# A state-space mixer: both units of a pair of x transposed by VectorE and a trip through DRAM, one of them multiplied by GpSimd

## The diff under test

`by_blocks` now holds for both units of a pair, except units 12 to 15 of the last group, which keep TensorE's transpose. VectorE transposes the even unit in quarter 4j+6 and the odd one in 4j+8 (before, the odd one in 4j+7). GpSimd multiplies the even unit by dt in quarter 4j+9, VectorE the odd one in 4j+12 as before. Each unit has its store and four loads; both use one `x_blocks` and one `x_rows`. The loads of the output weights stand one turn (two tiles) later in SyncE's program.

```diff
--- before.py
+++ after.py
@@ -135,7 +135,7 @@
 
 def by_blocks(g, u):
 
-    return u % 2 == 1 and not (g == G - 1 and u >= ALONE)
+    return not (g == G - 1 and u >= ALONE)
 
 
 OUT_QUARTERS = list(range(20, 48)) + [48, 50, 52, 54]
@@ -757,6 +757,7 @@
         s_parked = sem("s_parked")
         s_rows = sem("s_rows")
         s_xdt = sem("s_xdt")
+        s_pxdt = sem("s_pxdt")
         s_y = sem("s_y")
         s_dx = sem("s_dx")
         s_g = sem("s_g")
@@ -807,12 +808,6 @@
 
             return bs[:, lo:hi] if j % 3 == 2 else xs[:, j % 3, lo:hi]
 
-        def xt_done(g, u):
-
-            if g == G - 1 and u >= ALONE:
-                return g * J + ALONE // 2 + u - ALONE + 1
-            return g * J + u // 2 + 1
-
         def z_tokens(j, lo, hi):
 
             return cs[:, lo:hi] if j % 3 == 2 else zs[:, j % 3, lo:hi]
@@ -843,22 +838,26 @@
                 def load_tables(g):
 
                     wait(sp, s_exp, g * 2 * UNITS)
-                    wait(sp, s_xdt, g * UNITS)
+                    wait(sp, s_xdt, g * J)
+                    wait(sp, s_pxdt, g * J)
                     sp.dma_start(tok_g[:, :, :].rearrange("p a h -> p (a h)"), tables[g]).then_inc(s_tab, 16)
 
-                def park(g, j):
-
-                    sp.wait_ge(s_turn, g * J + j + 1)
-                    sp.dma_start(parked[j % 2], x_blocks[:, :, :, :].rearrange("p b c i -> p (b c i)")
+                def park(g, u):
+
+                    sp.wait_ge(s_turn, g * UNITS + u + 1)
+                    sp.dma_start(parked[u % 2], x_blocks[:, :, :, :].rearrange("p b c i -> p (b c i)")
                                  ).then_inc(s_parked, 16)
 
-                def load_x(g, j):
-
-                    sp.wait_ge(s_parked, 16 * (g * J + j + 1))
-                    wait(sp, s_xdt, g * UNITS + 2 * j)
+                def load_x(g, u):
+
+                    sp.wait_ge(s_parked, 16 * (g * UNITS + u + 1))
+                    if u % 2:
+                        sp.wait_ge(s_pxdt, g * J + u // 2 + 1)
+                    else:
+                        wait(sp, s_xdt, g * J + u // 2)
                     for b in range(4):
                         sp.dma_start(x_rows[b * SQ:(b + 1) * SQ, :, :, :].rearrange("k a c i -> k a (c i)"),
-                                     parked[j % 2].rearrange("(a k) (b r) -> b k a r", a=4, b=4)[b]
+                                     parked[u % 2].rearrange("(a k) (b r) -> b k a r", a=4, b=4)[b]
                                      ).then_inc(s_rows, 16)
 
                 def x_tile(a, first):
@@ -872,9 +871,6 @@
                 def group(g, late):
 
                     for a in range(TILES):
-                        at = x_tile(a, 8)
-                        if at and (late or not at[0]) and by_blocks(g - at[0], 2 * at[1] + 1):
-                            load_x(g - at[0], at[1])
                         if a == 6:
                             load_tables(g)
                         if a >= 6:
@@ -883,19 +879,26 @@
                             load_rows(g - 1, a + 12)
                         if late or a >= 4:
                             load_tile(g, a)
+                        at = x_tile(a, 8)
+                        if at and (late or not at[0]) and by_blocks(g - at[0], 2 * at[1]):
+                            load_x(g - at[0], 2 * at[1] + 1)
+                        at = x_tile(a, 6)
+                        if at and (late or not at[0]) and by_blocks(g - at[0], 2 * at[1]):
+                            park(g - at[0], 2 * at[1])
                         at = x_tile(a, 7)
-                        if at and (late or not at[0]) and by_blocks(g - at[0], 2 * at[1] + 1):
-                            park(g - at[0], at[1])
-                        if a in (6, 10, 14):
-                            load_out(g, (a - 6) // 4)
-                        if a == 0 and late:
+                        if at and (late or not at[0]) and by_blocks(g - at[0], 2 * at[1]):
+                            park(g - at[0], 2 * at[1] + 1)
+                            load_x(g - at[0], 2 * at[1])
+                        if a in (8, 12, 16):
+                            load_out(g, (a - 8) // 4)
+                        if a == 2 and late:
                             load_out(g - 1, 3)
 
                 group(0, False)
                 for g in range(1, G):
                     group(g, True)
-                load_x(G - 1, ALONE // 2 - 1)
                 load_rows(G - 1, 12)
+                load_x(G - 1, ALONE - 1)
                 load_rows(G - 1, 13)
                 load_out(G - 1, 3)
                 load_rows(G - 1, 14)
@@ -921,7 +924,11 @@
 
                 def y_of(g, units):
 
-                    pe.wait_ge(s_xdt, g * UNITS + units[-1] + 1)
+                    if by_blocks(g, units[0]):
+                        pe.wait_ge(s_pxdt, g * J + units[0] // 2 + 1)
+                        pe.wait_ge(s_xdt, g * J + units[0] // 2 + 1)
+                    else:
+                        pe.wait_ge(s_xdt, g * J + units[0] - ALONE // 2 + 1)
                     if units[0] == 0:
                         wait(pe, s_mean, g)
                     wait(pe, s_g, g * UNITS + units[-1] - 1)
@@ -942,10 +949,8 @@
                 def transpose_x(g, u):
                     j, n = u // 2, u % 2
                     pe.wait_ge(s_silu, g * CONVS + 4 + 2 * j + n + 1)
-                    if u == 0:
-                        wait(pe, s_g, g * UNITS)
-                    else:
-                        pe.wait_ge(s_xdt, g * UNITS + u)
+                    pe.wait_ge(s_xdt, g * J + u - ALONE // 2)
+                    pe.wait_ge(s_g, (G - 1) * UNITS)
                     for c in range(4):
                         a = n * HT + c * P
                         mm = pe.transpose(ps[:, BANK_X, c * P:(c + 1) * P], x_tokens(j, a, a + P), ident[:, :])
@@ -1021,7 +1026,7 @@
                     if o in (18, 19, 20):
                         pe.wait_ge(s_pfree, G * QUARTERS + o - 20)
                     if o == 21:
-                        pe.wait_ge(s_xdt, G * UNITS)
+                        pe.wait_ge(s_xdt, g * J + UNITS - ALONE // 2)
                     if o == 23:
                         pe.wait_ge(s_g, G * UNITS)
                     if o in (22, 29, 30):
@@ -1257,25 +1262,24 @@
                                              scalar=1.0, in1=ps[:, t % 3, :], op0=ALU.add,
                                              op1=ALU.mult).then_inc(s_pfree, 1)
 
-                def turn(g, j):
-
-                    dve.wait_ge(s_silu, g * CONVS + 6 + 2 * j)
-                    wait(dve, s_parked, 16 * (g * J + j))
+                def turn(g, u):
+                    j, n = u // 2, u % 2
+                    dve.wait_ge(s_silu, g * CONVS + 4 + u + 1)
+                    wait(dve, s_parked, 16 * (g * UNITS + u))
                     dve.transpose(x_blocks[:, :, :, :].rearrange("p b c i -> p c b i"),
-                                  x_tokens(j, HT, T).rearrange("p (c b k) -> p c b k", c=4, b=4)
+                                  x_tokens(j, n * HT, (n + 1) * HT).rearrange("p (c b k) -> p c b k", c=4, b=4)
                                   ).then_inc(s_turn, 1)
 
                 def times_dt(g, u):
                     j, n = u // 2, u % 2
-                    if u == 0:
+                    if by_blocks(g, u):
                         dve.wait_ge(s_tab, 16 * (g + 1))
-                    if by_blocks(g, u):
-                        dve.wait_ge(s_rows, 64 * (g * J + j + 1))
+                        dve.wait_ge(s_rows, 64 * (g * UNITS + u + 1))
                         wait(dve, s_y, g * UNITS + u - 1)
                         to = xdt[:, n, :, :, :].rearrange("p c e (d i) -> p c (e d) i", d=2)
                         of = x_rows[:, :, :, :].rearrange("p a c i -> p c a i")
                     else:
-                        dve.wait_ge(s_xt, xt_done(g, u))
+                        dve.wait_ge(s_xt, u - ALONE + 1)
                         to = xdt[:, n, :, :, :]
                         of = ps[:, BANK_X, :].rearrange("p (c e f) -> p c e f", c=4, e=2)
                     dve.tensor_tensor(to, of, dt_g[:, 4 * n:4 * n + 4, 2 * j:2 * j + 2].unsqueeze(3)
@@ -1341,8 +1345,11 @@
                 def group(g, late):
                     for t in range(QUARTERS):
                         at = member_at(t, 10, 2)
-                        if at and (late or not at[0]):
+                        if at and (late or not at[0]) and (at[1] % 2 or not by_blocks(g - at[0], at[1])):
                             times_dt(g - at[0], at[1])
+                        at = member_at(t, 6, 2)
+                        if at and (late or not at[0]) and by_blocks(g - at[0], at[1]):
+                            turn(g - at[0], at[1])
                         at = gate_at(g, t)
                         if at and (late or not at[0]):
                             gate_y(g - at[0], at[1])
@@ -1352,9 +1359,6 @@
                             other_taps(g, t)
```

(16 more changed lines are left out.)

## The program it belongs to

```python
xn = layernorm(x)                                  # 4 x 256 tokens x 512
proj = einsum('bsd,ed->bse', xn, in_proj_w)        # gate z, hBC, dt
hBC = silu(causal_conv4(hBC))                      # per channel, along the tokens
hs, Bm, Cm = split(hBC)                            # 128 heads x 64, 8 groups x 128 twice
dt = softplus(dt + dt_bias)
xch = hs * dt[..., None]                           # by token and head
Y = chunked_scan(Cm, Bm, decays(dt, A), xch) + hs * D
g = Y * silu(z)
out = rmsnorm_by_group(g) * norm_w @ out_proj_w.T
return x + out + ternary_ffn(xn)
```

## Baseline

| | |
|---|---|
| median of 3 | 1596.61 us (1596.05 to 1600.23) |
| the profiled execution | 1597.16 us, span 1595.4 us |
| busy: TensorE, its weight loads | 1564.7 us (98%), 1234.8 us (77%) |
| VectorE, ScalarE, GpSimd | 1322.1 (83%), 1176.4 (74%), 1067.2 us (67%) |
| granted TensorE clock, mean | 0.999 |
| DMA | 172.45 MB, mean 108 GB/s |
| shares of the chain that ended last | TensorE 61%, VectorE 9%, ScalarE 7%, DMA 6%, GpSimd 3% |

### Profiler output for the unedited kernel

One profiled execution on the slowest core, in us unless ns is written; L12 is line 12 of the kernel. 1 busy time (PEld: TensorE's weight loads), 2 busy tenths in 40 slices (PEclk: granted clock), 3 DMA queues, 4 the chain that ended last, 5 costly groups with the idle time before them and its releaser, 6 DMA issues.

```text
span 1595.4 us, 24890 instructions
## 1 busy us (share of the span) xinstructions
PE 1564.7 (98%) x8188; PEld 1234.8 (77%) x8188; DVE 1322.1 (83%) x1835; ACT 1176.4 (74%) x2878; POOL 1067.2 (67%) x686
## 2 busy tenths in 40 slices
PE   6999999999999999999999999999999999999998
PEld 5678777778777877777777877787777877777776
DVE  7972777788988898888988898888988898888986
ACT  5412598868888588868887688858887688858885
POOL 0910278866877577866877577757876577756777
PEclk9999999999999999999999999999999999999999
DMA  7000244433333333332333433322343333333331
GB/s 285 1 27 34 93 121 129 124 94 93 120 120 107 111 120 120 120 95 83 120 120 107 124 118 120 121 90 89 119 126 111 117 108 120 120 93 104 120 113 67
DMA packets 112256, 172.45 MB, mean 108 GB/s; under 512 B 10400, under 2 KB 44192, under 8 KB 112128
## 3 DMA queue, kind: packets, MB, share of 16 engines
q1 hardware_dynamic: 112128, 170.87, 34.1%
HBM read 150.64 MB, written 20.19 MB: 107 GB/s over the span
## 4 chain that ended last, share of the span: by engine, by line
PE 61%; DVE 9%; ACT 7%; DMA 6%; POOL 3%; issue 2%; SPq 2%; DVEq 0%; ACTq 0%
PE ps L917 34%; PE ps L978 5%; PE ps L980 5%; PE ps L979 5%; PE ps L933 5%; DMA parked<-x_blocks 3%; DMA c_row<-decays 2%; PE ps L937 2%; DVE cv L1217 2%; ACT dec L1120 2%; DVE wo_lo L1309 2%; PE ps L951 1%; DVE xdt L1281 1%; PE ps L961 1%; POOL dec L1463 1%
## 5 line engine op out<-in xcount | busy, mean ns | idle before, releaser
L1463 POOL TENSOR_TENSOR dec<-dec,cb 128x768 f32<-128x768 f32 x256 | 488.1, 1907 | 221.9 <-ACT dec L1130 220.9
L1217 DVE SCALAR_TENSOR_TENSOR cv<-ps,par,cv 128x510 f32<-128x510 f32 (+2 forms) x456 | 339.6, 745 | 121.6 <-ACT cv L1104 110.8
L917 PE MATMUL ps<-xn_hi,w_hi 128*128 128x512 f32 x1152 | 323.6, 402 | 4.7 <-POOL w_lo L1453 3.5
L1120 ACT ACTIVATE dec<-c_row,tok_g 128x128 f32<-128x128 f32 x1024 | 325.4, 392 | 0.0
L917 PE MATMUL ps<-xn_lo,w_hi 128*128 128x512 f32 x1152 | 316.7, 397 | 0.0
L917 PE MATMUL ps<-xn_hi,w_lo 128*128 128x512 f32 x1152 | 316.1, 396 | 0.0
L917 PEld LDWEIGHTS ps<-xn_hi,w_lo 128*128 128x128 f32 x1152 | 217.2, 189 | 52.6
L917 PEld LDWEIGHTS ps<-xn_lo,w_hi 128*128 128x128 f32 x1152 | 216.5, 188 | 52.9
L917 PEld LDWEIGHTS ps<-xn_hi,w_hi 128*128 128x128 f32 x1152 | 209.1, 188 | 49.6 <-POOL w_lo L1453 6.3
L1453 POOL TENSOR_TENSOR w_lo<-w_raw,w_hi 128x512 fp32r<-128x512 f32 x142 | 187.3, 1319 | 39.8 <-ACT w_hi L1077 39.8
L1472 POOL TENSOR_TENSOR g_lo<-zs,g_hi 128x512 fp32r<-128x512 f32 x94 | 142.5, 1516 | 105.1 <-ACT g_hi L1141 105.1
(11 more groups left out here) (160 smaller groups left out, 2532.9 us busy)
## 6 DMA issues: line engine op xcount, KB each, us to landing
c_row<-decays SPq DMA_DIRECT2D x128, 512.0 KB, 4.2
w_raw<-w_in SPq DMA_DIRECT2D x145, 260.0 KB, 3.5
wo_raw<-w_out SPq DMA_DIRECT2D x32, 513.0 KB, 3.8
parked<-x_blocks SPq DMA_DIRECT2D x62, 256.0 KB, 3.4
x_rows<-parked SPq DMA_DIRECT2D x248, 64.0 KB, 2.0
raw_g<-w_gate SPq DMA_DIRECT2D x4, 688.0 KB, 10.4
raw_u<-w_up SPq DMA_DIRECT2D x4, 688.0 KB, 14.7
raw_d<-w_down SPq DMA_DIRECT2D x3, 768.0 KB, 18.0
```

Source lines behind the costliest of these rows:

```text
L917: mm = pe.matmul(ps[:, t % 3, :], w[:, tile % 2, k, :], v[:, k, n * HT:(n + 1) * HT], start=(w is w_hi and v is xn_hi and k == 0), stop=(w ...
L1120: down = act.activation(dec[:, d, 2 * b + e, 2 * z, :], c_row[:, u % 2, e, c:c + P], ACT.Relu, bias=c_g[:, t, h:h + 1], scale=-1.0)
L1217: tap = dve.scalar_tensor_tensor(out=cur, in0=taps_view(ps[:, t % 3, :], 0, S - d), scalar=par[:, tile, 3 - d:4 - d], in1=cur, op0=ALU.mul ...
L1463: pool.tensor_tensor(v, v, cb[:, 2 * n + b, :, :].rearrange("p c l -> p (c l)") .unsqueeze(1).to_broadcast([P, 2, 3 * P]), ALU.mult).then_ ...
```

## Timing with the edit

New time over old: 1.0119, so slower.

The change made the kernel slower: 1615.8 us median (1614.17 to 1619.94) against 1597.3 us (1596.05 to 1600.23), a ratio of 1.0119 with a 95% interval of 1.0103 to 1.0135. 1567 us had been forecast, with a range of 1555 to 1588 us.

What follows compares the result with a forecast made beforehand. The prediction took TensorE to bound the steady stages: 1596.6 us less 39 us of transposes plus about 9 us lost to order gives 1567 us, range 1555 to 1588 us.

Steps and rivals of the forecast that it cites:

- TensorE is the bound: TensorE, steady stages: busy 98% of the span, waiting for almost nothing; the change takes 62 of its transposes of x off.
- What a unit is worth: TensorE's four transposes per unit: 0.59 to 0.65 us, so 37 to 40 us less work, the ceiling of the gain.
- VectorE pays nothing net: VectorE, each pair: loses a multiplication out of PSUM (0.68 us), gains a block transpose (0.71 us).
- GpSimd has room: GpSimd: 67% busy, idles over 50 of 200 us; gains a 1.36 us multiplication per pair, 84 us in all.
- the queue no longer stands still over a stored block: Queue, between storing and reloading one block: the wait of 5.85 us of landing, on the chain, goes away.
- the term for order: Low weights' 1.6 us slack mostly used by GpSimd's further 1.36 us, VectorE less idle, queue wait gone: loss about 9 us.
- The way to the other side: GpSimd's longer pass or row wait makes low weights 1 us late every pair: +25 us, 1621 us; slower given 0.13.

## Review

### Why the prediction was wrong

The main cause of the slowdown is one load in each of the eight groups: the first 513 KB of output weights are asked for too late. The change moved it two tiles later in SyncE's ordered program, where four reloads of rows and a store are issued ahead of it, so that it goes out 2.8 to 3.5 us behind the load of input weights, which waits for GpSimd's low weights. ScalarE stands 2.3 to 5.4 us for it in each group (31.5 us in nine waits); its decays, then GpSimd's product, multiplication and low weights slip one after the other, and TensorE stands 22.0 us in eight waits of 1.8 to 3.9 us. With this one load sent two tiles earlier and all else as changed, the kernel took 1591.62 us: 24.2 us less than changed, and 0.42% faster than before (ratio 0.9958, 0.9942 to 0.9975).

The prediction, point by point:

- That TensorE is the bound and sheds the transposes of 62 units was right. What a unit is worth was mis-sized: 0.59 to 0.65 us, 37 to 40 us in all. With the transposes doubled in the kernel before, a unit's four cost 0.24 us of the time. The traces show in part why taking them away gives less than their length. From the end of y to the end of the next projection it took 0.59 + 2.82 = 3.41 us with them; without them the projection behind y takes 3.00 us instead of 2.82, so 0.41 us comes back. The chain of the changed kernel (start, us, what):

```profile
291.19 0.22 PE ps L944 x4
291.41 3.00 PE ps L920 x12
```

  So the gain was 62 x 0.24 to 0.41 = 15 to 25 us, not 39. This is an estimate: the lower price is that of transposes added, the upper that of one place.
- That VectorE pays nothing net was nearly right: its count of instructions is the same, its busy time grew by 25 us. Its 62 multiplications out of SBUF, where both inputs (rows and the table of dt) lie there, took 0.82 to 2.34 us. Those out of PSUM, with only the table in SBUF, took 0.677 to 0.692 us, and before the change all 66 of them 0.675 to 0.692 us, most beside a busy GpSimd. The Trainium skill, "SBUF — State Buffer", section "Who interferes with whom", says that a VectorE instruction with two SBUF inputs contends with a GpSimd instruction that reads SBUF, and one with a single SBUF input does not; this trace agrees with that split.
- That GpSimd has room was true of its share (67%, now 71%; its busy time grew by 84 us, as forecast) and false of the stretch that matters. Its multiplication took 1.05 us in the median, less than the 1.36 us forecast, but it stands ahead of the low weights, and GpSimd stood 22.7 us in all right before it, where it waits for the rows. With the multiplication cut to an eighth the kernel took 14.1 us less. That is the second cause.
- That the queue no longer stands still over a stored block was right: 224 us of such waits became 2.6 us. It was booked as a help only; what the second store and four more reloads of each pair put ahead of other loads in the same program was not looked at.
- The step that failed is the term for order, 9 us. It weighed GpSimd and VectorE and left out the third part of the change, the later loads of output weights. With a gain of 15 to 25 us and a kernel 18.5 us slower, the losses come to about 33 to 44 us, an estimate. The traces show 30 us more of TensorE's matmuls standing for low weights (33.2 us against 3.5), 22.0 us of it at that one place, and a slower clock around the long stands (about 10 us by the granted clock of the windows, against 2 before). These overlap in part, so this is a rough count, not a full account.
- The way to the other side that was named, 1621 us, lies 5 us from the measured time, by luck. It had the right victim, the low weights, and the wrong rhythm: not 1 us in every pair, but 1.8 to 3.9 us once a group, behind a load that it did not mention.

The later loads are not a mistake by themselves. Made later alone, in the kernel before, they changed nothing (1597.4 against 1597.49 us), as nothing was issued between them and the input weights. Put back whole in the changed kernel they cost 87 us more (1702.39 us), since the queue then stood 256 us for VectorE with both units' stores and reloads behind it. What worked was the first load of a group early and the other three late; other mixtures were not tried. When VectorE did the even multiplication too, the kernel took 1680.36 us; why all of 65 us came of that was not settled, beyond its 37.9 us of idle time ahead of these multiplications.

### What to carry to other kernels

In an ordered queue program, a transfer goes out only after every wait and every issue ahead of it. For each transfer that you move, or put others in front of, add these up and compare with the time at which its consumer takes it: here six transfers ahead instead of one (input weights, four reloads, a store), at some 0.4 us each, made the difference, together with 1.3 us by which the wait in front ended later. Move it for the iterations where its own wait would block the queue and leave it where its buffer is long free. And price work taken off a pipelined engine by what follows starts sooner, not by its length: here part of the saving was lost to a slower start of the next stream.

### What the runs showed of the hardware

- Four 128-column transposes took 0.59 us on the chain behind y, eight took 1.02 us, and doubling them in 66 units moved the time by 15.9 us only.
- In the stretch shown SyncE's queue took 1.80 us to issue four reloads of 64 KB each and 0.43 us for one load of 513 KB, so the number of transfers counted there and not their bytes.
- TensorE's granted clock fell at some of its stands and not at others. Over the window of 10 us with the stand of 3.53 us and what follows it, it was 0.66 of 2.4 GHz, a mix of its two levels, 1.2 and 2.4 GHz; in the windows at the stands of 3.05 and 3.87 us it was 0.83, around that of 2.53 us 0.92 and 0.91, and at that of 2.80 us and the three shorter ones 1.00. Four matmuls of a projection that take 1.20 us at a restart took 2.07 and 2.08 us behind the stands of 3.53 and 3.05 us, and 1.21 us behind that of 3.87 us:

```profile
580.37 2.08 PE L920 MATMUL ps<-xn_hi,w_hi 128*128 128x512 f32 x4 [3.05 <-POOL w_lo L1457]
```

- GpSimd's multiplication of 128x512 by a broadcast table took 1.04 us at the least, 1.05 us in the median and 1.57 us at the most, where its sum of two full operands of that size took 1.27, 1.29 and 1.76 us.
